# Base rows moved from GpSimd to VectorE, in a block of state-space mixer and token-routed attention

## The chip, the cores and the metric

One core of a Trainium2 chip runs the whole kernel, in one launch. The metric is the device time of that launch in microseconds (us), as the median of three runs. Five engines work side by side, each through its own list of instructions in order: TensorE (PE in the profile, its weight loads PEld), VectorE (DVE), ScalarE (ACT), GpSimd (POOL) and SyncE (SP), which issues most transfers. They meet only in semaphores: an instruction adds to one, another engine waits for a count.

## The reference

Eight sequences of 1024 tokens with 256 features each, all float32. For each sequence: a layer norm scaled and shifted by a condition, a state-space mixer, and a residual; then a second norm, a feed-forward layer that attends over 127 tokens picked by a router, and a second residual. Cut to what matters:

```python
h = layernorm(x) * (1 + ca) + sa
# the mixer
xm = silu(causal_conv(h @ Wx.T));  z = h @ Wz.T
B, C = xm @ Wb.T, xm @ Wc.T                      # 8 heads of 64 states
dt = softplus(xm @ Wdt.T + b_dt)
state_t = exp(dt_t * a) * state_{t-1} + (dt_t * B_t) x_t;  y_t = C_t . state_t
x = x + ga * ((groupnorm(y + d * xm) * silu(z)) @ Wout.T)
# the layer on 127 tokens of each sequence
h = layernorm(x) * (1 + cb) + sb
weights = h @ router_w + router_b
picked = the 127 tokens of largest weight, in the order of the sequence
q, k = rope(rmsnorm(h[picked]) @ wq), rope(... @ wk);  v = ... @ wv
a = softmax(q k^T / 4 + mask[picked, picked])    # 16 heads of 16
x1 = h[picked] + (a v) @ wo
x2 = x1 + gelu(rmsnorm(x1) @ w1) @ w2
out = h for tokens not picked, x2 * weight for the picked ones
x = x + gb * out
```

## The kernel before

The kernel works through the eight sequences, called batches 0 to 7, one at a time. Batch b's mixer (projections, convolution, the B and C products, dt, then a scan in eight chunks of 128 tokens) runs together with the feed-forward layer of batch b - 1, called f in the code, and this holds for batches 1 to 7; after batch 7 the layer of the last sequence runs alone (the tail). Each engine has a function `batch(b, f)` that writes out by hand, in one list, which steps of the mixer and of the layer alternate. Nothing plans at run time: the order in those lists and the semaphores set everything.

Banks of PSUM are handed round in two rings of four: `proj` for the mixer's products, `ffn` for the layer's. A `Ring` gives each job a bank; `full(b, job)` is the wait until TensorE has filled it, `read(b, job)` the wait until it has been emptied, `prev` until the job before it in the same bank has been emptied. So the order of the jobs in a ring and the order of TensorE's list belong together.

The B and C products are made by a scheme of seven products per half of the sequence (`bc_product`, its matmul in L1854). Products 5, 6, 7 and 4 take as their input sums of quarters of x, which GpSimd forms in `x_half_sums` (L671 to L689), four 128x512 instructions for each half, in one buffer for both halves. ScalarE copies products out of the banks (`bc_copy`), VectorE adds others (`bc_add`, L1273 to L1280).

Dt: TensorE's `dt_proj`, VectorE's `dt_rows` (L1292 to L1295, adds the bias), TensorE's `dt_cols` (L1872, turns them), VectorE's `dt_cols`, ScalarE's `softplus`, VectorE's `decay_steps` (L1305 to L1314), TensorE's running sums (`decay_sums`, L1879).

The layer, on VectorE: `ffn_norm` (the picked tokens), `ffn_mask`, `ffn_angles` (L1594 to L1607, eleven short instructions on 128x16 or less, linked by semaphores, from positions to the arguments of ScalarE's sine), `ffn_rope`, `ffn_scores` (L1633 to L1647: scale and mask, maximum, negation, for four groups of four heads), `ffn_probs` (L1649 to L1656), `ffn_x1`, `ffn_rest` (L1671 to L1676, four instructions). TensorE turns the probabilities in `ffn_AT` (L2128 to L2136), 127 of 128 columns, as the picked tokens are 127.

The base rows are what every token gets, picked or not: gb * h + x. ScalarE normalises the rows x into the tile `Mt` (`second_norm`, L888 to L895). `fold_base_rows` (L738, GpSimd) multiplies the condition's scale and shift by gb into two rows, and `base_rows` (L769, GpSimd) then does three 128x512 instructions, linked by semaphores, for each of four pairs of chunks: times the scale row, plus the shift row, plus x. SP stores each pair to the output (`base_stores`, L540). The same tile `Mt` first holds the one-hot rows and the mask of the layer, and later the masked scores of the scan, so `masked` (L1364) waits for the stores. The picked rows are scattered over the output last (`scatter`, L808). For the last batch a function `base` exists on VectorE (L1554) and on GpSimd (L756), each for two of its pairs.

GpSimd's list for a batch is: first x sums, gather of the picked tokens, two small powers for norms, second x sums, pads, folding, base rows, then `rest` (carry factors, scatter, decays of the scan).

Of the kernel before, what the change touches and what calls it, by code (L numbers as in the profile page):

```python
# [23 lines left out]
P = 128  # L24
# [22 lines left out]
BASE_ORDER = (2, 0, 1, 3)  # L47
TIE = 2.0 ** -126
CHAINS = {"A": 4, "V": 9, "D": 8, "S": 3, "G": 20, "R": 33}
# [72 lines left out]
def adaln_block(nc, x, wxT, wzT, wbT, wcT, wdtT, woT, cols, bdt, loga, mask, pos, rw, rb,  # L122
                wqkv, wo, w1, w2, lncols, cT, wmod, out):
    ctx = ExitStack()
    with ctx:
# [179 lines left out]
        def cg_(b):  # L305

            return CT[:, 1, 0, D:2 * D] if b == NB - 1 else hn

        def sg_(b):

            return CT[:, 1, 1, 0:D] if b == NB - 1 else x1s
# [91 lines left out]
        row_step = sig("base_row_step", 8)  # L403
# [47 lines left out]
        def J_P(half, p, g):  # L451
# [9 lines left out]
                     (J_P(1, 4, 1), 1), (J_P(1, 3, 1), 2)]  # L461
# [23 lines left out]
        def _(sp):  # L485
# [87 lines left out]
            for b in range(1, NB):  # L573
                x1_stores(b - 1)
                base_stores(b - 1, BASE_ORDER)
                carries(b)
                if b < NB - 1:
                    prefetch(b)
                out_weights(b)
                loads(b)  # L580
# [8 lines left out]
        def _(pool):  # L589
# [81 lines left out]
            def x_half_sums(b, half):  # L671
# [4 lines left out]
                if half:  # L676
                    pool.wait_ge(*proj.full(b, J_P(0, 4, 1)))
# [8 lines left out]
                g.tensor_tensor(t[:, 1], x22, t[:, 0], ALU.subtract).then_inc(x_summed, 1)  # L686
                g.tensor_tensor(t[:, 2], x22, x12, ALU.subtract).then_inc(x_summed, 1)
# [50 lines left out]
            def fold_base_rows(b):  # L738

                if b < NB - 1:  # L740
                    pool.wait_ge(*ffn.full(b, F_HNT))
# [26 lines left out]

            def base_rows(b):  # L769

                h2 = h2_(b)
                pool.wait_ge(base_rows_ready, at(base_rows_ready, b, 1))
                for i, j in enumerate(BASE_ORDER):
                    q = slice(2 * j, 2 * j + 2)
                    pool.wait_ge(hn2_ready, at(hn2_ready, b, 2 * i + 2))
                    g.tensor_tensor(h2[:, q, :], h2[:, q, :], cg_(b).unsqueeze(1).broadcast_to([P, 2, D]), ALU.mult
                                    ).then_inc(row_step, 1)
                    pool.wait_ge(row_step, at(row_step, b, 2 * i + 1))
                    g.tensor_tensor(h2[:, q, :], h2[:, q, :], sg_(b).unsqueeze(1).broadcast_to([P, 2, D]), ALU.add
                                    ).then_inc(row_step, 1)  # L780
                    pool.wait_ge(row_step, at(row_step, b, 2 * i + 2))
                    g.tensor_tensor(h2[:, q, :], h2[:, q, :], xr[:, q, :], ALU.add).then_inc(base_ready, 1)
# [49 lines left out]
            for b in range(1, NB):  # L832
                x_half_sums(b, 0)
                gather(b - 1)
                small_pow(b - 1, fv_ready, fr_ready, 0)
                small_pow(b - 1, fs_ready, frr_ready, 2)
                x_half_sums(b, 1)
                pads(b - 1)
                fold_base_rows(b - 1)
                base_rows(b - 1)  # L840
# [12 lines left out]
        def _(act):  # L853
# [221 lines left out]
            def batch(b, f, last=False):  # L1075
# [45 lines left out]
                if f is not None:  # L1121
                    ffn_v(f)
                    second_norm(f, BASE_ORDER)
# [21 lines left out]
                right_rows(b)  # L1145
                bc_copy(b, 1, 4, 1)
# [33 lines left out]
        def _(dve):  # L1180
# [413 lines left out]
            def ffn_angles(b):  # L1594
# [5 lines left out]
                chR(dve, b, v.tensor_scalar(trn[:, :, :], trn[:, :, :], ROUND, None, ALU.add))  # L1600
                chR(dve, b, v.tensor_scalar(trn[:, :, :], trn[:, :, :], -ROUND, None, ALU.add))
# [31 lines left out]
            def ffn_scores(b, groups):  # L1633

                dve.wait_ge(*ffn.read(b, F_MSEL))
                for r in groups:
                    q, h = F_SC + r, slice(4 * r, 4 * r + 4)
                    dve.wait_ge(*ffn.full(b, q))
                    if b == NB - 1:
                        dve.wait_ge(base_stored[r], at(base_stored[r], b, 16))  # L1640
                    v.scalar_tensor_tensor(scr[:, h, 0:NSEL],  # L1641
                                           ffn.bank(q)[:, :].rearrange("p (m n) -> p m n", m=4)[:, :, 0:NSEL],
                                           float(HD) ** -0.5, msel[:, 0:NSEL].unsqueeze(1).broadcast_to([P, 4, NSEL]),
# [728 lines left out]
```

## Time and profile before

| | us |
|---|---|
| median of three runs | 1365.9 (1363.39 to 1367.09) |
| the profiled execution, its own time | 1363.04 |
| its span, first to last instruction | 1361.3 |
| TensorE busy | 1275.1 (94% of the span) |
| VectorE busy | 996.1 (73%) |
| ScalarE busy | 683.4 (50%) |
| GpSimd busy | 561.1 (41%) |

TensorE's granted clock is 0.991 of full speed over the span. One batch takes some 159 us (batch 2 runs from 298.92 to 457.91); the tail takes the last 108 us. How to read the rows further down: in a timeline, the first number is the start in us from the span's start, the second the time from that start to the end of the last of the instructions merged in the row, then engine, source line, operation, result<-operands, shapes, and how many are merged; a bracket at the end gives the engine's idle time ahead of the row and what ended it. Durations of a long chain of matmuls overlap at their ends.

### The profile page before, as it was taken

How to read it: one execution, taken by the hardware profiler on the slowest of the kernel's cores; microseconds unless marked ns; L12 is line 12 of the kernel's file. 1: busy time of each engine (PE TensorE's matmuls, PEld its weight loads, DVE VectorE, ACT ScalarE, POOL GpSimd, SP SyncE). 2: the span in 40 equal slices, each digit the busy share in tenths (PEclk: the TensorE clock that was granted, in tenths of full speed). 3: DMA queues.
4: the chain of work that ended last, by engine and by line, in shares of the span. 5: the costliest groups of instructions: out<-in, count | busy, mean ns of one | idle time of the engine just before them, and what ended most of it. 6: DMA issues, size and time to landing. Idle time of an engine off the chain costs nothing.

```text
span 1361.3 us, 28821 instructions
## 1 busy us (share of the span) xinstructions
PE 1275.1 (94%) x11286; PEld 966.9 (71%) x11293; DVE 996.1 (73%) x2543; ACT 683.4 (50%) x1343; POOL 561.1 (41%) x607
## 2 busy tenths in 40 slices
PE   7998999999989999899999999899998997999985
PEld 3687667776878677786677768686777866777643
DVE  3737787687875788767876878757887679767672
ACT  4634544655465653645446454655536463463313
POOL 5216226361356324472263613653234622645130
PEclk9999999999999999999999999999999998999998
DMA  7005001330004100240013300032002400132010
GB/s 269 2 12 146 24 9 37 77 100 32 20 32 100 64 32 20 70 125 20 13 35 79 100 32 20 32 88 75 32 20 71 123 17 16 36 79 68 32 52 4
DMA packets 61783, 75.31 MB, mean 55 GB/s; under 512 B 8520, under 2 KB 48328, under 8 KB 61648
## 3 DMA queue, kind: packets, MB, share of 16 engines
q1 hardware_dynamic: 55632, 67.12, 16.8%
q0 software_dynamic: 6016, 6.35, 1.8%
q8 instruction: 90, 1.47, 0.4%
q14 instruction: 45, 0.37, 0.1%
HBM read 55.28 MB, written 18.11 MB: 54 GB/s over the span
## 4 chain that ended last, share of the span: by engine, by line
PE 68%; DVE 20%; issue 5%; DMA 3%; POOL 1%; ACT 1%; POOLq 0%; SPq 0%; DVEq 0%; ACTq 0%
PE ps L1821 16%; PE ps L1854 14%; PE ps L2026 8%; PE ps L1914 4%; PE ps L1962 3%; PE ps L2170 2%; DMA BT<-x 2%; PE ps L2180 2%; DVE xT L1262 2%; PE ps L1925 2%; PE ps L1904 2%; DVE mx L1646 2%; PE ps L2135 2%; PE ps L2101 2%; DVE EC L1641 1%
## 5 line engine op out<-in xcount | busy, mean ns | idle before, releaser
L1854 PE MATMUL ps<-hT,ws_s 128*128 128x256 f32 x896 | 204.8, 381 | 0.0
L1854 PEld LDWEIGHTS ps<-hT,ws_s 128*128 128x128 f32 x896 | 167.1, 190 | 21.8
L1262 DVE SCALAR_TENSOR_TENSOR xT<-xc,cols_s,xT 128x512 f32<-128x512 f32 x192 | 139.7, 774 | 2.3
L1371 DVE TENSOR_TENSOR Mt<-ps,Eg 128x512 f32<-128x512 f32 x128 | 82.3, 685 | 77.8 <-ACT Eg L978 55.9
L1854 PE MATMUL ps<-xT,wb_s 128*128 128x256 f32 x512 | 118.2, 385 | 3.2 <-ACT xT L921 3.2
L1821 PE MATMUL ps<-hT,wx_s 128*128 128x512 f32 x256 | 117.6, 603 | 3.0 <-ACT hT L877 3.0
L1821 PE MATMUL ps<-hT,wz_s 128*128 128x512 f32 x256 | 112.8, 593 | 0.1
L2026 PE MATMUL ps<-CT,xT 128*128 128x256 f32 x512 | 111.9, 379 | 0.9 <-DVE xT L1462 0.9
L1854 PEld LDWEIGHTS ps<-xT,wb_s 128*128 128x128 f32 x512 | 98.2, 193 | 20.3 <-issue 7.3
L2026 PEld LDWEIGHTS ps<-CT,xT 128*128 128x128 f32 x512 | 97.2, 190 | 17.8 <-issue 5.0
L989 ACT ACTIVATE XB<-ps 128x512 f32<-128x512 f32 x64 | 38.3, 598 | 110.7 <-PE ps L1925 110.7
L754 POOL TENSOR_TENSOR rstdb<-rstdb,mhalf 128x2 f32<-128x2 f32 x32 | 25.7, 802 | 163.8 <-DVE rstdb L1498 163.8
L1821 PEld LDWEIGHTS ps<-hT,wz_s 128*128 128x128 f32 x256 | 47.9, 190 | 55.4 <-issue 54.2
L1821 PEld LDWEIGHTS ps<-hT,wx_s 128*128 128x128 f32 x256 | 46.1, 190 | 53.3 <-issue 51.7
L705 POOL TENSOR_TENSOR EC<-EC,CT 128x512 f32<-128x512 f32 x64 | 79.9, 1276 | 0.6
L978 ACT ACTIVATE Eg<-ps 128x512 f32<-128x512 f32 x128 | 69.4, 595 | 19.7 <-PE ps L1950 19.6
L1962 PE MATMUL ps<-CT,BT 64*64 64x128 f32 x2048 | 67.2, 270 | 8.9 <-issue 8.0
L805 POOL TENSOR_TENSOR sm<-sm,mhalf 128x1 f32<-128x1 f32 x24 | 14.4, 600 | 147.5 <-DVE sm L1667 116.6
L711 POOL TENSOR_TENSOR xT<-xT,cols_s 128x512 f32<-128x512 f32 x64 | 67.2, 1051 | 12.5 <-PE ps L1925 11.9
L951 ACT ACTIVATE CT<-ps 128x512 f32<-128x512 f32 x64 | 37.9, 592 | 66.8 <-PE ps L1854 66.8
L1914 PE MATMUL ps<-Mt,XB 128*64 128x128 f32 x1024 | 70.3, 279 | 0.0
L1962 PEld LDWEIGHTS ps<-CT,BT 64*64 64x64 f32 x2048 | 57.9, 133 | 16.3 <-issue 10.7
(323 smaller groups left out, 2870.7 us busy)
## 6 DMA issues: line engine op xcount, KB each, us to landing
EC<-carry_scratch SPq DMA_DIRECT2D x32, 512.0 KB, 8.8
xr<-x SPq DMA_DIRECT2D x8, 1024.0 KB, 10.1
x_scratch<-xr SPq DMA_DIRECT2D x32, 256.0 KB, 2.1
BT<-x SPq DMA_DIRECT2D x7, 1024.0 KB, 6.0
out<-Mt SPq DMA_DIRECT2D x28, 256.0 KB, 2.1
CT<-woT SPq DMA_DIRECT2D x8, 512.0 KB, 6.4
modrow<-mod_scratch SPq DMA_DIRECT2D x8, 384.0 KB, 7.5
w_s<-w SPq DMA_DIRECT2D x2, 1024.0 KB, 12.8
```

The source lines that it names most:

```text
L705: g.tensor_tensor(s, s, CT[:, half, k, :], ALU.mult).then_inc(CE_ready, 1)
L711: g.tensor_tensor(s, s, cols_s[:, :, 5:6].broadcast_to([P, KC, P]), ALU.mult).then_inc(scaled_ready, 1)
L951: a.activation((BT if p in (2, 6) else CT)[:, half, 2 * g:2 * g + 2, quarter(0, p in (2, 4))], proj.bank(q)[:, :].rearrange("p (m n) -> p ...
L978: a.activation(Eg[:, s * HALF:(s + 1) * HALF], ps[s][:, :], ACT.Exp).then_inc(Eg_ready, 1)
L989: a.activation(XB[:, c % 2, 0, :], ps[6][:, :], ACT.Copy).then_inc(Xd_ready, 1)
L1262: ins = v.scalar_tensor_tensor(dst, xcv[:, m, half * HALF + tap:half * HALF + tap + HALF], cols_s[:, m, tap:tap + 1], dst, ALU.mult, ALU.add)
L1371: v.tensor_tensor(Mt[:, c % 2, s * HALF:(s + 1) * HALF], ps[2 + s][:, :], Eg[:, s * HALF:(s + 1) * HALF], ALU.mult).then_inc(Mt_ready, 1)
L1821: ins = t_.matmul(bank[:, :], w[:, k, m * P:(m + 1) * P], hT[:, k, half * HALF:(half + 1) * HALF], start=k == 0, stop=k == KD - 1)
L1854: ins = t_.matmul(proj.bank(q)[:, i * HALF // 2:(i + 1) * HALF // 2], w[:, k, m * P:(m + 1) * P], rhs[:, k, :], start=p in (1, 5) and i + ...
L1914: ins = t_.matmul(y_tile(k, slice(64 * hh, 64 * hh + 64)), XB[:, c % 2, 0, h * STATE:(h + 1) * STATE], Mt[:, c % 2, r * HALF + k * P:r * H ...
L1962: ins = t_.matmul(ps[2 + s][d, k * P:(k + 1) * P], BT[r, c // 4, k, o + d.start:o + d.stop], CT[r, c // 4, k, chunk(c)], start=True, stop= ...
L2026: ins = t_.matmul(ps[4 + j][:, i * D:(i + 1) * D], xT[:, k, t * P:(t + 1) * P], wog_s[:, k, :], start=k == 0, stop=k == KC - 1)
```

## The change

VectorE does the base rows of all batches but the last: its function `base` is called for pairs 0, 1 and 2 ahead of `ffn_scores` and for pair 3 ahead of the scan, after `ffn_rest`; GpSimd's `base_rows` is gone. The folded rows lie in the condition's own tile `modrow` and no longer in `hn` and `x1s`. ScalarE normalises pairs 0, 1 and 2 where it did all four, and pair 3 after `right_rows`; SP stores pair 3 after the carry's transfers. GpSimd's second x sums come in two parts, and the folding stands between them, with a wait for the finished angles; its pads move ahead of the two small powers. VectorE's angles are cut in two: `ffn_turns`, four instructions, then `dt_rows`, then the rest. The last two B and C products change places on TensorE, and VectorE's last addition stands ahead of `ffn_rest`. Scores and their turning take 128 columns in place of 127.

```diff
-CHAINS = {"A": 4, "V": 9, "D": 8, "S": 3, "G": 20, "R": 33}
+CHAINS = {"A": 4, "V": 9, "D": 8, "S": 3, "G": 20, "R": 41}
...
         def cg_(b):
-            return CT[:, 1, 0, D:2 * D] if b == NB - 1 else hn
+            return CT[:, 1, 0, D:2 * D] if b == NB - 1 else modrow[:, 1, :]
         def sg_(b):
-            return CT[:, 1, 1, 0:D] if b == NB - 1 else x1s
+            return CT[:, 1, 1, 0:D] if b == NB - 1 else modrow[:, 0, :]
...
-                     (J_P(1, 4, 1), 1), (J_P(1, 3, 1), 2)]
+                     (J_P(1, 3, 1), 2), (J_P(1, 4, 1), 1)]
...
# SyncE
-                base_stores(b - 1, BASE_ORDER)
+                base_stores(b - 1, (0, 1, 2))
                 carries(b)
+                base_stores(b - 1, (3,), 3)
...
# GpSimd
-            def x_half_sums(b, half):
+            def x_half_sums(b, half, f=None):
...
                 if half:
-                    pool.wait_ge(*proj.full(b, J_P(0, 4, 1)))
+                    pool.wait_ge(*proj.full(b, J_P(0, 5, 1)))
...
                 g.tensor_tensor(t[:, 1], x22, t[:, 0], ALU.subtract).then_inc(x_summed, 1)
+                if half and f is not None:
+                    fold_base_rows(f)
+                if half:
+                    pool.wait_ge(*proj.full(b, J_P(0, 4, 1)))
                 g.tensor_tensor(t[:, 2], x22, x12, ALU.subtract).then_inc(x_summed, 1)
...
             def fold_base_rows(b):
                 if b < NB - 1:
-                    pool.wait_ge(*ffn.full(b, F_HNT))
+                    pool.wait_ge(ang_ready, at(ang_ready, b, 1))
...
                 gather(b - 1)
+                pads(b - 1)
                 small_pow(b - 1, fv_ready, fr_ready, 0)
                 small_pow(b - 1, fs_ready, frr_ready, 2)
-                x_half_sums(b, 1)
-                pads(b - 1)
-                fold_base_rows(b - 1)
-                base_rows(b - 1)
+                x_half_sums(b, 1, b - 1)
                 rest(b, b - 1, last=b == NB - 1)
...
# ScalarE
-                    second_norm(f, BASE_ORDER)
+                    second_norm(f, (0, 1, 2))
...
                 right_rows(b)
+                if f is not None:
+                    second_norm(f, (3,))
                 bc_copy(b, 1, 4, 1)
...
# VectorE
-            def ffn_angles(b):
+            def ffn_turns(b):
                 dve.wait_ge(pos_loaded, at(pos_loaded, b, 16))
...
                 chR(dve, b, v.tensor_scalar(trn[:, :, :], trn[:, :, :], ROUND, None, ALU.add))
+
+            def ffn_angles(b):
                 chR(dve, b, v.tensor_scalar(trn[:, :, :], trn[:, :, :], -ROUND, None, ALU.add))
...
-                    v.scalar_tensor_tensor(scr[:, h, 0:NSEL],
...
+                    v.scalar_tensor_tensor(scr[:, h, :], ffn.bank(q)[:, :].rearrange("p (m n) -> p m n", m=4),
+                                           float(HD) ** -0.5, msel[:, :].unsqueeze(1).broadcast_to([P, 4, P]),
                                            ALU.mult, ALU.add).then_inc(ffn.drain(q), 1)
...
                 if f is not None:
-                    ffn_angles(f)
+                    ffn_turns(f)
                 dt_rows(b)
                 if f is not None:
+                    ffn_angles(f)
                     ffn_gate(f)
...
                 decay_steps(b)
                 if f is not None:
+                    base(f, 0, 0)
+                    base(f, 1, 1)
+                    base(f, 2, 2)
                     ffn_scores(f, (0, 1))
...
                 if f is not None:
-                    dve.wait_ge(base_ready, at(base_ready, f, 4))
                     ffn_x1(f)
+                bc_add(b, 1, 3, 1)
+                if f is not None:
                     ffn_rest(f)
+                    base(f, 3, 3)
                 else:
                     fold_ln()
-                bc_add(b, 1, 3, 1)
                 scan(b, last)
...
# TensorE
-                        ins = t_.matmul(ffn.bank(F_SC + r)[:, m * P:m * P + NSEL], qT[q, m, :], kT[q, m, 0:NSEL],
+                        ins = t_.matmul(ffn.bank(F_SC + r)[:, m * P:(m + 1) * P], qT[q, m, :], kT[q, m, :],
...
-                        ins = t_.transpose(bank[0:NSEL, m * P:(m + 1) * P], scr[:, 4 * r + m, 0:NSEL], ident[:, :])
+                        ins = t_.transpose(bank[:, m * P:(m + 1) * P], scr[:, 4 * r + m, :], ident[:, :])
...
+                bc_product(b, 1, 3, 1)
                 bc_product(b, 1, 4, 1)
-                bc_product(b, 1, 3, 1)
```

## Rows read from the trace of the kernel before

**Rows 1.** The page's engine table: busy us, share of the span, instructions.

```profile
PE 1275.1 (94%) x11286; PEld 966.9 (71%) x11293; DVE 996.1 (73%) x2543; ACT 683.4 (50%) x1343; POOL 561.1 (41%) x607
```

**Rows 2.** Waits of TensorE, whole span: waiting line, releaser: us, times, longest.

```profile
PE ps L1872 <- DVE xc L1294: 10.8, 7, 1.6
PE ps L1962 <- issue: 8.0, 7, 1.5
...
PE ps L2135 <- DVE EC L1654: 6.0, 8, 1.0
...
PE ps L1854 <- DVE CT L1279: 4.0, 6, 0.7
PE ps L1879 <- DVE xc L1311: 3.8, 7, 0.6
```

**Rows 3.** Timeline of TensorE, batch 2: start us, us, instruction, idle before it.

```profile
373.86 1.93 PE L1864 MATMUL ps<-xT,wdt_s 128*32 128x256 f32 x32
...
393.64 5.45 PE L1854 MATMUL ps<-hT,ws_s 128*128 128x256 f32 x24
...
404.27 3.11 PE L2135 MATMUL ps<-ident,EC 128*127 128x128 f32 x16 [0.81 <-DVE EC L1654]
...
417.84 3.84 PE L2170 MATMUL ps<-ftmp,w_s 128*128 128x128 f32 x32
```

**Rows 4.** Timeline of VectorE, the same batch.

```profile
374.06 1.10 DVE L1597 TENSOR_SCALAR ang<-invf,posf 128x16 f32<-128x16 f32 x1
...
379.46 0.48 DVE L1294 TENSOR_SCALAR xc<-ps,bdt_s 128x256 f32<-128x256 f32 x1
...
384.90 0.29 DVE L1631 COPY Sst<-ps 128x128 f32<-128x128 f32 x1 [0.37 <-PE ps L2090]
...
393.79 0.69 DVE L1641 SCALAR_TENSOR_TENSOR EC<-ps,Sst 128x508 f32<-128x508 f32 x1 [3.88 <-PE ps L2123]
...
395.23 1.28 DVE L1647 TENSOR_SCALAR mx<-mx 128x4 f32<-128x4 f32 x1
...
416.01 0.69 DVE L1279 TENSOR_TENSOR BT<-BT,ps 128x512 f32<-128x512 f32 x1
424.35 1.29 DVE L1371 TENSOR_TENSOR Mt<-ps,Eg 128x512 f32<-128x512 f32 x2 [7.65 <-ACT Eg L978]
```

**Rows 5.** Timeline of GpSimd, the same batch.

```profile
373.33 1.80 POOL L687 TENSOR_TENSOR hT<-xT 128x512 f32<-128x512 f32 x1
...
377.25 0.75 POOL L742 TENSOR_TENSOR ftmp<-modrow 128x256 f32<-128x256 f32 x1
...
384.67 1.28 POOL L776 TENSOR_TENSOR Mt<-Mt,ftmp 128x512 f32<-128x512 f32 x1 [5.99 <-ACT Mt L894]
```

**Rows 6.** Timeline of VectorE in the tail, where GpSimd is idle.

```profile
1304.16 1.42 DVE L1560 TENSOR_TENSOR EC<-EC,CT 128x512 f32<-128x512 f32 x2
...
1314.28 0.23 DVE L1597 TENSOR_SCALAR ang<-invf,posf 128x16 f32<-128x16 f32 x1
...
1316.01 0.17 DVE L1606 TENSOR_SCALAR ang<-ang 128x16 f32<-128x16 f32 x1
...
1325.80 0.69 DVE L1641 SCALAR_TENSOR_TENSOR EC<-ps,Sst 128x508 f32<-128x508 f32 x1
...
1327.32 0.69 DVE L1641 SCALAR_TENSOR_TENSOR EC<-ps,Sst 128x508 f32<-128x508 f32 x1
```

**Rows 7.** Timeline of ScalarE, batch 2.

```profile
384.96 3.06 ACT L894 ACTIVATE Mt<-xr,mrsb,rstdb 128x256 f32<-128x256 f32 x6 [0.43 <-PE ps L2090]
...
415.75 0.38 ACT L1064 ACTIVATE ftmp<-ps 128x256 f32<-128x256 f32 x1
```

**Rows 8.** TensorE's weight loads by form: count, busy us, mean ns.

```profile
L2135 PEld LDWEIGHTS ps<-ident,EC 128*127 128x127 f32 x128 | 16.6, 189 | 16.1 <-issue 16.1
...
L2112 PEld LDWEIGHTS ps<-ident,EC 128*128 128x128 f32 x64 | 7.3, 147 | 0.2 <-DVE Sst L1631 0.2
```

**Rows 9.** Stores of base rows, on the page: count, KB, us to landing.

```profile
out<-Mt SPq DMA_DIRECT2D x28, 256.0 KB, 2.1
```

More of the change, by code:

```diff
@@ L46 @@
 DT_FLOOR = 2.0 ** -60
-BASE_ORDER = (2, 0, 1, 3)
 TIE = 2.0 ** -126
-CHAINS = {"A": 4, "V": 9, "D": 8, "S": 3, "G": 20, "R": 33}
+CHAINS = {"A": 4, "V": 9, "D": 8, "S": 3, "G": 20, "R": 41}
 PER_BATCH = {}
@@ L402, in adaln_block @@
         base_step = sig("base_step", 8)
-        row_step = sig("base_row_step", 8)
         x1_stored = sig("x1_stored", 64)
@@ L767, in base @@
                 g.tensor_tensor(h2[:, q, :], h2[:, q, :], xr[:, q, :], ALU.add).then_inc(base_step, 1)
[L769 to L782, printed above, removed]
             def take_waits():
@@ L1640, in ffn_scores @@
                         dve.wait_ge(base_stored[r], at(base_stored[r], b, 16))
-                    v.scalar_tensor_tensor(scr[:, h, 0:NSEL],
-                                           ffn.bank(q)[:, :].rearrange("p (m n) -> p m n", m=4)[:, :, 0:NSEL],
-                                           float(HD) ** -0.5, msel[:, 0:NSEL].unsqueeze(1).broadcast_to([P, 4, NSEL]),
+                    v.scalar_tensor_tensor(scr[:, h, :], ffn.bank(q)[:, :].rearrange("p (m n) -> p m n", m=4),
+                                           float(HD) ** -0.5, msel[:, :].unsqueeze(1).broadcast_to([P, 4, P]),
                                            ALU.mult, ALU.add).then_inc(ffn.drain(q), 1)
@@ L1758, in _ @@
             ffn_gate(f)
+            ffn_turns(f)
             ffn_angles(f)
```

## The prediction, made before the changed kernel was run

> **What bounds the kernel now.** I read four views, each narrower than the last. The page's engine table comes first: TensorE is busy 1275.1 of 1361.3 us, so 86 us is the whole of its idle time and VectorE, with 996 us, is no bound by its sum [rows 1]. The view of waits, for TensorE alone, then says who ends that idle time. Five lines of it belong to the stretch that the change touches, each once per batch: dt rows late (10.8 us in 7 waits), the first scores of the scan (8.0), the turning of the probabilities (6.0 in 8, one of them in the tail), a bank that VectorE had not read (4.0 in 6), the running sums of dt (3.8) [rows 2]. The reader should see 7 waits each: batches 1 to 7, in which the feed-forward layer of the batch before runs between the mixer's products. What shortens these waits counts sevenfold; all batches have one shape, so I work in batch 2.
>
> The third view is VectorE's timeline there, and its point is durations. The instruction of L1597 on 128x16 takes 1.10 us, the four negated maxima of L1647 take 1.28 us; in the tail, with GpSimd idle, the same L1597 takes 0.23 us and the nine instructions from L1597 to L1606 run from 1314.28 to 1316.18, 1.90 us, against 374.06 to 379.46, where dt rows follow them, 5.4 us, in batch 2 [rows 4, 6]. The fourth view, GpSimd's timeline, shows what is different: its x sums (L687 at 373.33) lie over the angles, and its twelve base instructions, the first at 384.67 (1.28 us each), over the dt steps and the scores [rows 5]. So GpSimd's base rows, off the path themselves, lengthen VectorE's short instructions, on which TensorE waits.
>
> A rule of the Trainium skill fits this: SBUF — State Buffer, section Who interferes with whom, says that a VectorE instruction with two SBUF inputs and a GpSimd instruction that reads SBUF shut each other out. The trace agrees (1.10 against 0.23 us). The same rule speaks against the change, as the moved base instructions have two SBUF inputs: one that met a GpSimd instruction would cost 1.3 us more by it. I return to that as a rival.
>
> **The change, part by part, in batch 2.**
>
> *Dt rows between the angles, GpSimd's sums in two parts.* The first two sums stay where they are and end when L687 now begins, 373.3; the mask instruction ends at 373.9. The four instructions ahead of dt rows then take 4 x 0.21 = 0.85 us (1.90 / 9 each), to 374.8. The dt product ends at 375.79 [rows 3], so dt rows run at 375.8 in place of 379.46, 3.6 us earlier, where TensorE stands 10.8 / 7 = 1.54 us for them: that wait goes whole [rows 2]. The angles' other six end near 377.6, two us earlier than now. Only then does GpSimd fold the two base rows (0.75 each [rows 5]) and take its last two sums (1.28 each where nothing hinders, as the base instruction of the same size); they end near 377.6 + 1.5 + 2.6 = 381.7, and their product comes after the scores, past 391, so that hold costs nothing. From the other side: if the first sums slip over the four short instructions, these take 1.1 us each and the 1.54 us stays. GpSimd's two pads move ahead of a small power that waits for VectorE anyway: nothing, at worst their own 1.1 us.
>
> *Base rows by VectorE, three pairs ahead of the scores.* A pair is three 128x512 instructions. The tail has them on VectorE: 1.42 us for two, so 0.71 each and 2.14 a pair with its links, 6.4 us for three [rows 6]. Where do they fit? The selected mask is copied at 384.90 [rows 4]; with TensorE 1.54 us earlier that is 383.4 to 383.7. Four dt steps at some 0.23 (the unhindered small instruction) end near 384.6; the running sums then are ready before TensorE asks, so that its 3.8 / 7 = 0.54 us goes too. The three pairs end near 391.0. The scores, now taken at 393.79, will be there at 393.8 - 1.54 - 0.54 = 391.7. So the base rows fill VectorE's present wait (3.88 us [rows 4]) and what the dt steps give back, with 0.6 us to spare. Without that cover they cost up to 6.4 us a batch; beyond the spare each us is a us. ScalarE normalises three pairs at 0.51 an instruction [rows 7], 3.1 us from the selected mask on, always one pair ahead of VectorE.
>
> *Scores to probabilities.* VectorE's chain of scores begins at 393.79 [rows 4] and sets the pace until TensorE has turned the last group, at 404.27 + 3.11 = 407.4 [rows 3]. Undisturbed, one group of scores takes 1327.32 - 1325.80 = 1.52 us [rows 6], and two negations of 1.28 shrink to 0.17: 2.2 us. VectorE is then through two groups at 393.79 + 3.04 = 396.8 and stands 0.5 us for the product that it adds next (two of the three that run from 393.64 in 5.45 us [rows 3], so 397.3); 1.6 to 1.7 us is left. The wait for the bank (4.0 / 6 = 0.67 [rows 2]) lies inside this, not beside it.
>
> *128 keys.* One column in 128 is added to scores and turning, 4 elements in 512 for VectorE: under 0.02 us each. A load of 127 columns takes 189 ns, one of 128 columns 147 [rows 8]. Groups come at VectorE's pace, so only the last one's four count: 4 x 0.042 = 0.17 us. With the chain above, 1.8 us for this stretch. The Trainium skill, TensorE: Matmul & The Clock Gate, section on Fast Weight Load, gives a fast load to 128 columns only where the type is not fp32; by it these fp32 loads gain nothing and the total is 1.2 us less. The row says otherwise, and I take the row.
>
> *One pair ahead of the scan.* VectorE now adds the last B product at 416.01, behind the four instructions that close the layer, and the first scores of the scan stand 8.0 / 7 = 1.1 us for it [rows 2, 3]. With the product first on TensorE and the addition ahead of those four, that wait goes. What is late next is ScalarE: it takes two more normalisations (1.02 us) ahead of its copy of the turned rows, which ends at 416.13 now [rows 7], so 417.2; the product of L2170 that needs it starts at 417.84 now [rows 3]. It gains 0.64, not 1.1. The four closing instructions (2 us) and the fourth pair (2.14) then run in VectorE's wait of 7.65 us ahead of the first masked scores [rows 4]. SP issues that pair's store behind the carry's transfers, and no longer ahead of them; it lands 2.1 us after issue [rows 9], some 6 us before the second masked scores, which overwrite the rows, and the wait for the base rows ahead of the layer's residual is dropped.
>
> *Sum.* 1.54 + 0.54 + 1.8 + 0.64 = 4.5 us in each of 7 batches, 31.6 us. The tail keeps its order and gains 0.2. The profiled execution took 1363.04 us, so 1331.2; the median of the three runs lies 2.9 above it, which gives 1334.
>
> **The rivals.**
>
> *GpSimd still stands in the way.* The first sums slip over the turns, or the last two over the dt steps: terms one and two (2.1 us) stay, 2.4 x 7 = 17 us, 1349. For it: the margins are 0.6 and 1.7 us. Against it: the order is held by waits, not by chance.
>
> *Slower: base rows ahead of the scores at GpSimd's pace.* If VectorE did each at 1.28 + 0.07 (blocked, or paying for its two SBUF reads), nine take 12.1 us, 5.1 more than the 7.0 there is. The scores come 5.1 us late, against a gain of 4.5: 0.6 x 7 more than now, 1370. It decides from 1.28 us an instruction. Against it: 0.71 in the tail, and no GpSimd instruction lies in that stretch. By the skill's rule on the shared port it needs such an instruction.
>
> *Given back at the scan.* The fourth pair's store or the carry's transfers hold the scan where it is now, and all but 0.5 us a batch is lost: about 1363. The store would have to land 6 us later than its row says.
>
> *More than that.* ScalarE's two normalisations hide (0.45) and all sixteen turns count (0.67 for 0.17): 5.4 x 7 = 38 us, 1328.
>
> **How the numbers follow.** Forecast 0.66, with a range of its own of 1329 to 1341 (each term off by a fifth, or the 1.8 down to 1.0); GpSimd in the way 0.14; slower 0.05; given back 0.06; more 0.09. The range from 1325 to 1350 holds the forecast, the better case and the first rival, and leaves out the last ones. A change under 0.3% (4 us, the spread of the runs shown) can't be told from none: that is the case given back, 0.06. Faster: 0.66 + 0.14 + 0.09 = 0.89; slower 0.05.
>
> **What would show it.** In the changed profile L1597 and its followers take about 0.2 us, TensorE's waits for dt rows, for the running sums and ahead of the first scores are gone, VectorE's base instructions take 0.7 us each and end before the scores come, the turns load in some 145 ns, and a new wait of under 0.5 us for ScalarE's copy stands ahead of L2170's product. A batch takes 154.5 us in place of 159. I am wrong if the scores find VectorE still in the base rows, if the last sums lie over the dt steps, or if the second masked scores wait for a store.

## The result, and the profile after

The changed kernel takes 1331.81 us (median, 1330.82 to 1333.47) beside 1365.38 us for the kernel before (1363.39 to 1367.09) on the same chip: ratio 0.9756, 95% interval 0.9739 to 0.9773. Forecast was 1334, in a range from 1325 to 1350. The profiled execution took 1330.82 us, its span 1329.1, which is 32.2 us less than the span before. Run once more among the experiments, the kernel took 1333.23 us (0.9757, 0.9724 to 0.9790).

The page's engine table of the changed kernel, to be read against [rows 1]:

```profile
PE 1268.6 (95%) x11293; PEld 965.1 (73%) x11293; DVE 990.4 (75%) x2627; ACT 681.8 (51%) x1343; POOL 452.4 (34%) x523
```

VectorE got 84 instructions more (2543 to 2627) and yet 6 us less of busy time, because its short ones are no longer stretched. GpSimd lost 109 us of work. TensorE's idle time fell from 86.2 to 60.5 us.

TensorE's waits in the changed kernel (line, releaser: us, times, longest), against [rows 2]:

```profile
PE ps L2130 <- DVE EC L1643: 7.4, 32, 0.4
...
PE ps L2165 <- ACT ftmp L1050: 2.8, 8, 0.5
```

Four of the five waits of [rows 2] are gone from batches 1 to 7: dt rows, the bank, the first scores of the scan, and the running sums (one of 0.4 us is left, in batch 0, and was there before). The fifth grew, from 6.0 us in 8 waits to 7.4 in 32: TensorE now waits once for each group of probabilities, 0.41 us for the first and 0.18 for the next three. So a larger sum in this view is not a worse stretch; the timeline has to say when it ends. L2165 is the new wait that the prediction named: one of the 8, of 0.5 us, is the tail's and was there before, so 2.3 / 7 = 0.33 us.

TensorE in batch 2 of the changed kernel, against [rows 3] (start us, us, instruction, idle before it):

```profile
373.25 0.38 PE L1867 MATMUL ps<-ident,xc 128*128 128x128 f32 x2
...
384.88 1.17 PE L2118 MATMUL ps<-EC 32*128 32x128 f32 x32
...
395.30 0.63 PE L2130 MATMUL ps<-ident,EC 128*128 128x128 f32 x4 [0.41 <-DVE EC L1643]
...
398.19 1.89 PE L1849 MATMUL ps<-hT,ws_s 128*128 128x256 f32 x8
...
408.04 3.84 PE L2165 MATMUL ps<-ftmp,w_s 128*128 128x128 f32 x32 [0.33 <-ACT ftmp L1050]
```

VectorE in the same stretch, against [rows 4]:

```profile
368.94 0.23 DVE L1585 TENSOR_SCALAR ang<-invf,posf 128x16 f32<-128x16 f32 x1
...
370.80 0.48 DVE L1282 TENSOR_SCALAR xc<-ps,bdt_s 128x256 f32<-128x256 f32 x1 [1.20 <-PE ps L1859]
...
373.93 1.31 DVE L1291 SCALAR_TENSOR_TENSOR xc<-xc 128x64 f32<-128x64 f32 x1
...
379.29 1.42 DVE L1548 TENSOR_TENSOR Mt<-Mt,modrow 128x512 f32<-128x512 f32 x2 [0.22 <-ACT Mt L880]
...
384.85 0.69 DVE L1550 TENSOR_TENSOR Mt<-Mt,xr 128x512 f32<-128x512 f32 x1
386.14 0.69 DVE L1631 SCALAR_TENSOR_TENSOR EC<-ps,Sst 128x512 f32<-128x512 f32 x1 [0.60 <-PE ps L2118]
...
387.59 0.17 DVE L1636 TENSOR_SCALAR mx<-mx 128x4 f32<-128x4 f32 x1
...
390.02 0.69 DVE L1267 TENSOR_TENSOR CT<-CT,ps 128x512 f32<-128x512 f32 x1 [0.75 <-ACT CT L937]
...
407.53 1.42 DVE L1548 TENSOR_TENSOR Mt<-Mt,modrow 128x512 f32<-128x512 f32 x2
...
414.56 1.29 DVE L1359 TENSOR_TENSOR Mt<-ps,Eg 128x512 f32<-128x512 f32 x2 [4.88 <-ACT Eg L964]
```

The base rows run from 379.29 to 385.54, 6.25 us where 6.4 was worked out, and VectorE then stands 0.60 us for the scores: the predicted margin of 0.6. The angle instruction of L1585 takes 0.23 us where L1597 took 1.10, the negation 0.17 where it took 1.28 (in before the first two of the four negations took 1.28 and 1.25 us, the other two 0.17 already; the prediction reads 1.28 for all four, but its sum counts two). The fourth pair runs inside the wait ahead of the masked scores.

A period, from the start of one out product to the next, sums it up. The chain of waits has these starts for batch 2, the first fence of before, the second of after:

```profile
315.91 13.81 PE ps L2026 x64
474.90 13.81 PE ps L2026 x64
```

```profile
310.78 13.81 PE ps L2021 x64
465.11 13.81 PE ps L2021 x64
```

So 158.99 us became 154.33. The seven periods gain 4.21, 4.66, 4.48, 4.39, 4.63, 4.87 and 3.89 us, together 31.1; the tail gains 0.15. The remaining 0.9 us lies ahead of the first out product, which starts between 153.8 and 157.3 us in the kernels of this study, though they share the code ahead of it: I count it as scatter. Within batch 2, counted from the start of the out product:

| TensorE reaches | before | after | gained up to there | this step | forecast |
|---|---|---|---|---|---|
| turning of dt | 64.18 | 62.47 | 1.71 | 1.71 | 1.54 |
| scores | 76.62 | 74.10 | 2.52 | 0.81 | 0.54 |
| first product after the turned probabilities | 91.31 | 87.41 | 3.90 | 1.38 | 1.8 |
| product behind the turned rows (L2170, now L2165) | 101.93 | 97.26 | 4.67 | 0.77 | 0.64 |
| next out product | 158.99 | 154.33 | 4.66 | 0.0 | 0 |

### The profile page after: what moved, and what is told of

The parts are those of the page before. It is cut to its first block, busy times and chain, and to the rows that moved or that the text cites. A ratio compares the mean times of both kernels' runs of the same rounds, so it can differ in the third digit from the quotient of the medians.

```text
span 1329.1 us, 28855 instructions
## 1 busy us (share of the span) xinstructions
PE 1268.6 (95%) x11293; PEld 965.1 (73%) x11293; DVE 990.4 (75%) x2627; ACT 681.8 (51%) x1343; POOL 452.4 (34%) x523
## 4 chain that ended last, share of the span: by engine, by line
PE 76%; DVE 12%; ACT 5%; DMA 3%; issue 2%; POOL 1%; POOLq 0%; SPq 0%; DVEq 0%; ACTq 0%
PE ps L1849 21%; PE ps L1816 16%; PE ps L2021 8%; PE ps L1909 4%; PE ps L1957 3%; PE ps L2165 2%; PE ps L2175 2%; PE ps L1920 2%; PE ps L1899 2%; DVE EC L1643 2%; ACT xc L954 2%; DMA BT<-x 2%; PE ps L2096 2%; PE ps L1972 2%; PE ps L1929 1%
## 5 line engine op out<-in xcount | busy, mean ns | idle before, releaser
L1849 PE MATMUL ps<-hT,ws_s 128*128 128x256 f32 x896 | 204.7, 381 | 0.0
L1849 PEld LDWEIGHTS ps<-hT,ws_s 128*128 128x128 f32 x896 | 167.2, 190 | 21.9
L1849 PE MATMUL ps<-xT,wb_s 128*128 128x256 f32 x512 | 118.6, 386 | 3.4 <-ACT xT L907 3.4
L1849 PEld LDWEIGHTS ps<-xT,wb_s 128*128 128x128 f32 x512 | 98.4, 194 | 20.8 <-issue 7.6
L937 ACT ACTIVATE BT<-ps 128x512 f32<-128x512 f32 x64 | 37.9, 592 | 64.3 <-PE ps L1849 64.3
L913 ACT ACTIVATE zs<-ps 128x512 f32<-128x512 f32 x64 | 36.9, 595 | 63.1 <-PE ps L1816 63.1
```

The source lines that it names most:

```text
L937: a.activation((BT if p in (2, 6) else CT)[:, half, 2 * g:2 * g + 2, quarter(0, p in (2, 4))], proj.bank(q)[:, :].rearrange("p (m n) -> p ...
L1849: ins = t_.matmul(proj.bank(q)[:, i * HALF // 2:(i + 1) * HALF // 2], w[:, k, m * P:(m + 1) * P], rhs[:, k, :], start=p in (1, 5) and i + ...
```

## The experiments

The diffs go from the changed kernel to the experiment. A period is the mean of the first six; the changed kernel's is 154.82 us, that of before 159.36.

**The same kernel again.** No edit; the yardstick for the three that follow.

> The changed kernel once more, beside the next three, for their comparison. All theories: 1332 us, ratio 0.975 to 0.977 to the kernel before, a batch of 154.3 to 155.2 us in the trace.

Measured: 1333.23 us, ratio 0.9757 (0.9724 to 0.9790), period 154.78.

**Dt rows between the angles, and the sums in two parts.** Each undone alone, then both.

```diff
 # angles whole, ahead of dt rows
                     ffn_turns(f)
+                    ffn_angles(f)
                 dt_rows(b)
-                if f is not None:
-                    ffn_angles(f)
```

```diff
 # second x sums in one piece, folding behind them
-                if half and f is not None:
-                    fold_base_rows(f)
...
                 g.tensor_tensor(t[:, 3], x21, t[:, 1], ALU.subtract).then_inc(x_summed, 1)
+                if half and f is not None:
+                    fold_base_rows(f)
```

> The changed kernel with all ten angle instructions ahead of the dt rows again. Theory (it is GpSimd's sums over the angles that made the dt rows late, and either half of this part alone removes that): undisturbed, ten instructions take 2.1 us from 368.8 and end at 370.9, when the dt product is just there (370.65), and TensorE asks for the turned rows only at 373.25: no wait, 1332 us, at most 0.1 us a batch lost. Rival (the cut in the angles is what brought the 1.54 us): the wait ahead of the turning of dt comes back, 7 x 1.5 = 11 us, 1343; if both halves share it, 1338.

> The changed kernel with GpSimd's second x sums in one piece again, the folding after them; the cut in the angles stays. Theory: the four instructions ahead of the dt rows are hindered again (0.9 to 1.2 us each in place of 0.2), the dt rows end near 372.6, still ahead of 373.25: 1332 us, no wait of TensorE for them. Rival (the hold on GpSimd brought the gain): 1.54 us a batch come back, 1343; shared, 1338.

> Both undone: sums in one piece and all ten angle instructions ahead of the dt rows, base rows still on VectorE. Theory: the hindered angles take 5.4 us again, the dt rows come 1.5 to 1.7 us late for TensorE in each of 7 batches: 1343 to 1344 us. Rival (that stretch has slack since the base rows left GpSimd, so that the wait is absorbed later): 1332 to 1335.

Measured: 1333.13 us (0.9769, 0.9746 to 0.9793), 1332.76 (0.9766, 0.9742 to 0.9790), and both together 1332.88 (0.9774, 0.9745 to 0.9804); periods 154.98, 154.96 and 154.79. The first two cost nothing, as I expected. The third I expected to bring the wait for dt rows back, and it did not. The time is that of the rival (1332 to 1335), but not its mechanism: TensorE has no idle time ahead of the turning of dt in any batch, so nothing is absorbed later. TensorE in batch 2, then VectorE with both undone:

```profile
371.25 0.41 PE L1867 MATMUL ps<-ident,xc 128*128 128x128 f32 x2
```

```profile
366.89 1.10 DVE L1585 TENSOR_SCALAR ang<-invf,posf 128x16 f32<-128x16 f32 x1
368.03 1.22 DVE L1586 SCALAR_TENSOR_TENSOR trn<-ang,phase 128x16 f32<-128x16 f32 x1
369.29 0.18 DVE L1588 TENSOR_SCALAR trn<-trn 128x16 f32<-128x16 f32 x1
369.50 0.17 DVE L1591 TENSOR_SCALAR trn<-trn 128x16 f32<-128x16 f32 x1
369.71 0.60 DVE L1593 SCALAR_TENSOR_TENSOR ang<-trn,ang 128x16 f32<-128x16 f32 x3
...
370.63 0.48 DVE L1282 TENSOR_SCALAR xc<-ps,bdt_s 128x256 f32<-128x256 f32 x1
```

GpSimd there:

```profile
367.92 1.30 POOL L690 TENSOR_TENSOR hT<-xT,hT 128x512 f32<-128x512 f32 x1
370.80 0.73 POOL L745 TENSOR_TENSOR modrow<-modrow 128x256 f32<-128x256 f32 x1 [1.58 <-DVE ang L1596]
```

And VectorE in before at the same place, just behind the first row of [rows 4]:

```profile
375.20 1.22 DVE L1598 SCALAR_TENSOR_TENSOR trn<-ang,phase 128x16 f32<-128x16 f32 x1
376.45 0.89 DVE L1600 TENSOR_SCALAR trn<-trn 128x16 f32<-128x16 f32 x1
377.38 0.65 DVE L1601 TENSOR_SCALAR trn<-trn 128x16 f32<-128x16 f32 x1
378.06 1.07 DVE L1603 SCALAR_TENSOR_TENSOR ang<-trn,ang 128x16 f32<-128x16 f32 x3
```

GpSimd's pads at that time:

```profile
376.31 0.55 POOL L800 MEMSET EC<- 128x512 f32 x1
376.77 0.54 POOL L801 MEMSET ftmp<- 128x512 f32 x1
```

The sums hinder two angle instructions in both kernels, 1.10 and 1.22 us. But in before GpSimd goes on at once with these two pads and the folding (L742 at 377.25 [rows 5], L743 at 377.94), and they stretch the next ones by 0.71, 0.48 and 0.47 us, 1.66 together: the size of the 1.54 us wait. With both edits undone GpSimd stands idle there, as its pads are done earlier and its folding waits for the angles. So neither the place of dt rows nor the split of the sums was needed to remove the wait, and by these rows those two moves removed it. No run undoes the pads' move or the folding's wait, so this second half rests on the two traces, and their shares stay open.

**Base rows back on GpSimd.** All four pairs, in the changed order; ScalarE normalises all four early, SP stores them in one row, and everything else is as changed.

```diff
+                for i, j in enumerate((0, 1, 2, 3)):
...
+                    g.tensor_tensor(h2[:, q, :], h2[:, q, :], cg_(b).unsqueeze(1).broadcast_to([P, 2, D]), ALU.mult
...
+                base_rows(b - 1)
                 rest(b, b - 1, last=b == NB - 1)
...
-                    base(f, 0, 0)
-                    base(f, 1, 1)
-                    base(f, 2, 2)
                     ffn_scores(f, (0, 1))
...
                     ffn_rest(f)
-                    base(f, 3, 3)
```

> The changed kernel with the base rows of all four pairs back on GpSimd, after its x sums, ScalarE normalising all four pairs early and the stores in one row; angles, sums, keys and the order of the last products as changed. Theory (GpSimd's reading hinders VectorE's short instructions between scores and probabilities): the negated maxima take about 1.28 us again, 2.6 to 3.7 us a batch, less 0.3 as ScalarE's late normalisation is gone: 1350 to 1356 us. Rival (the dt part of the change brought the gain, the base rows' engine is of no account): 1330 to 1334.

Measured: 1345.72 us, 0.9873 (0.9846 to 0.9900), period 157.06. The direction is the theory's, but the cost is 2.24 us a period where more was expected. VectorE there, the first and the second negation:

```profile
389.40 0.89 DVE L1650 TENSOR_SCALAR mx<-mx 128x4 f32<-128x4 f32 x1
...
391.63 0.17 DVE L1650 TENSOR_SCALAR mx<-mx 128x4 f32<-128x4 f32 x1
```

Of the four negations the first and the third are hindered, 0.89 and 0.97 us in place of 0.17: 1.52 us together. Through it TensorE waits 1.61 us for the first group, and this has a price of its own. TensorE behind that wait, then the table by stretch of the same kernel (stretch, length, busy time and count of PE, PEld, DVE, ACT and POOL, granted clock, share and rate of the transfers):

```profile
398.62 0.63 PE L2140 MATMUL ps<-ident,EC 128*128 128x128 f32 x4 [1.61 <-DVE EC L1657]
...
401.98 2.47 PE L1859 MATMUL ps<-hT,ws_s 128*128 128x256 f32 x8
```

```profile
397.00:399.40 2.40, 0.64 (x5) 0.42 (x4) 2.31 (x7) 2.40 (x12) 0.00 (x0) 1.00 0.31 109
399.40:402.00 2.60, 2.57 (x13) 2.16 (x14) 2.49 (x9) 2.00 (x4) 0.00 (x0) 0.56 0.01 3
```

TensorE was busy 0.64 of 2.40 us, and in the next 2.6 us the granted clock is 0.56, near the lower of its two levels, 1.2 of 2.4 GHz. The eight products that start at 401.98 take 2.47 us, in the changed kernel 1.89 (at 398.19). In batch 2 L2175, the L2165 of the changed kernel, comes 2.15 us later behind the out product: 1.52 of stretched negations and 1.03 of clock (0.46 from VectorE's last division to the next product, 0.57 in that product), less 0.4, as the wait for ScalarE's copy is gone. Six of the seven batches have this slower product (2.47 to 2.75 us), one does not (1.89).

One term is not tested by this run. In before GpSimd took pair 2 first, which ScalarE normalised early (from 383.44), and began 0.23 us ahead of the mask's copy [rows 4, 5]; here pair 0 is first, GpSimd begins at 381.14, 1.29 us behind that copy, and the dt steps are over (0.2 us each). So the running sums don't wait, and the share of the base rows in that wait rests on the traces of before and after alone.

**All four pairs ahead of the scores.**

```diff
                     base(f, 2, 2)
+                    base(f, 3, 3)
                     ffn_scores(f, (0, 1))
...
                     ffn_rest(f)
-                    base(f, 3, 3)
```

ScalarE normalises all four early here too, and SP stores them in one row.

> The changed kernel with the fourth pair ahead of the scores too (ScalarE normalises all four early, stores in one row). Theory (three pairs fill VectorE's free time up to 0.6 us, each further us is a us): the scores start 2.06 - 0.6 = 1.45 us later on VectorE; ScalarE's late normalisation gives back 0.4: 1.0 us a batch, 1339 us. Rival (the base rows ahead of the scores are hidden in any case): 1329, as only the 0.4 us is left.

Measured: 1338.79 us, 0.9806 (0.9784 to 0.9828), period 156.08, 1.26 us more. VectorE there shows no idle time ahead of the scores:

```profile
390.17 0.68 DVE L1628 SCALAR_TENSOR_TENSOR EC<-ps,Sst 128x512 f32<-128x512 f32 x1
```

The fourth pair takes 2.05 us (388.12 to 390.17) and had 0.60 of room, so the scores are taken some 1.45 us late, of which the period shows 1.26, with the wait for ScalarE's copy ahead of the turned rows' product (0.33 us) given back; 1.0 a period and 1339 were expected. Three pairs is what fits.

**GpSimd kept busy during VectorE's base rows.** 20 multiplications that read SBUF (the diff), or in their place 40 memsets (`g.memset(x1s, 0.0)`) that only write; the results are used by nobody. VectorE waits for the last of them ahead of `ffn_x1`, long after they end; all else is the changed kernel.

```diff
+                for i in range(20):
+                    g.tensor_tensor(x1s, wz_s[:, 0, 0:D], wz_s[:, 1, 0:D], ALU.mult).then_inc(extra_done, 1)
+                    pool.wait_ge(extra_done, at(extra_done, b - 1, i + 1))
```

> The changed kernel with 20 linked 128x256 multiplications of two weight rows added to GpSimd behind its x sums, their result used by nobody, over the stretch of the base rows and the scores. Theory (a VectorE instruction with two SBUF inputs and a GpSimd instruction that reads SBUF shut each other out): the base instructions go from 0.71 to 1.3 us or more each, the scores come 5 us late or more: 1367 to 1390 us. Rival (the base rows are bound by VectorE alone, GpSimd is of no account to them): 1332 to 1340, 0.71 us each.

> The same with 40 linked memsets of 128x256 in place of the multiplications: GpSimd writes and reads nothing. Theory: the base instructions stay at 0.71 us; only copies and one-input instructions with scalars are hindered, each by at most one memset (about 0.4 us): 1332 to 1338. Rival (any GpSimd instruction shuts VectorE out): as with the multiplications, 1355 us or more.

Measured: 1360.6 us beside the multiplications (0.9973, 0.9961 to 0.9985; period 158.61), 1331.62 beside the memsets (0.9758, 0.9729 to 0.9788; period 154.72). VectorE, GpSimd, TensorE and the table by stretch, with the multiplications:

```profile
387.24 2.35 DVE L1553 TENSOR_TENSOR Mt<-Mt,modrow 128x512 f32<-128x512 f32 x2
389.63 1.10 DVE L1555 TENSOR_TENSOR Mt<-Mt,xr 128x512 f32<-128x512 f32 x1
...
394.05 0.68 DVE L1636 SCALAR_TENSOR_TENSOR EC<-ps,Sst 128x512 f32<-128x512 f32 x1
```

```profile
380.72 19.63 POOL L830 TENSOR_TENSOR ftmp<-wz_s 128x256 f32<-128x256 f32 x20
```

```profile
398.65 3.68 PE L1855 MATMUL ps<-xT,ws_s 128*128 128x256 f32 x8 [2.81 <-DVE CT L1272]
```

```profile
397.00:400.00 3.00, 1.34 (x3) 1.17 (x4) 2.18 (x5) 2.35 (x11) 2.69 (x5) 0.78 0.00 0
400.00:404.00 4.00, 4.00 (x14) 3.05 (x14) 3.39 (x9) 3.59 (x17) 0.35 (x1) 0.74 0.00 0
```

And with the memsets:

```profile
379.22 1.41 DVE L1552 TENSOR_TENSOR Mt<-Mt,modrow 128x512 f32<-128x512 f32 x2
```

```profile
374.21 14.68 POOL L829 MEMSET ftmp<- 128x256 f32 x40
```

Beside reading GpSimd instructions a base instruction takes 1.1 to 1.2 us in place of 0.71 (the first two, 0.9 on average), and the nine end after the scores have come, which VectorE takes 3.5 us later behind the out product than in the changed kernel; beside writing ones it keeps its 0.71. (The pads are writing ones too and did stretch L1600, but that is a TENSOR_SCALAR; beside the memsets one TENSOR_SCALAR of the dt steps takes 0.39 in place of 0.19.) So the mechanism of the rival *base rows ahead of the scores at GpSimd's pace* is real, and the change escapes it only because GpSimd has nothing to read there. Its price was short of the 1.28 us from which I had it turn into a loss: even so hindered the kernel is not slower than before, and under the 1367 us from which I expected it. A part of the price is TensorE's clock: behind the wait of 2.81 us the stretches up to 404.00 show 0.78 and 0.74, and eight products take 3.68 us, in the changed kernel 1.89 (at 391.27). The Trainium skill, SBUF — State Buffer, section Who interferes with whom, says that a VectorE instruction with two SBUF inputs contends with a GpSimd instruction that reads SBUF and not with one that only writes; these two runs agree, and so does the two-input L1598 of before, 1.22 us against 0.17 for the same instruction now (the prediction's example, L1597, has one tensor and one column as inputs). In the same section a lock of this pair lets the second one fully block until the first is done; the rows of before fit that, as L1597 ends at 375.16 and L1598 at 376.42, each 0.03 us behind GpSimd's instruction over it (375.13 and 376.39). With the multiplications both sides lose, VectorE's 0.71 becoming 1.1 to 1.2 and each multiplication 0.98 on average (19.63 / 20), 0.72 at the least.

**ScalarE's order.** The copy of product 7 ahead of the first exponentials, alone, and with the fourth pair's normalisation behind the copy of the turned rows.

```diff
 # one: ahead of the exponentials
-                if f is not None:
-                    ffn_softmax(f, (0,))
...
-                    ffn_softmax(f, (1, 2))
+                    ffn_softmax(f, (0, 1, 2))
 # two, added to one
                 right_rows(b)
-                if f is not None:
-                    second_norm(f, (3,))
...
                     ffn_hnbT(f)
+                    second_norm(f, (3,))
```

> The changed kernel with one exchange on ScalarE: its copy of product 7 (second half, first bank) goes ahead of the first four exponentials, as VectorE's next addition stood 0.75 us for that copy. Theory: VectorE then waits for product 5 alone, until 389.5 in place of 390.0 of batch 2, and the turning of the probabilities comes 0.4 to 0.5 us earlier: 3 us less than the changed kernel, 1328.5, ratio 0.973. Rival (the exponentials, 0.5 us later, become the late ones): 1332.

> The same, and ScalarE normalises the fourth pair after its copy of the turned rows, where TensorE stood 0.33 us for that copy. Theory: 0.35 us a batch more, 1326 us, ratio 0.971. Rival (the table load for the next function, or the fourth pair, comes late for the scan): no better than the first exchange alone, 1328.5 to 1332.

Measured: 1331.08 us (0.9764, 0.9744 to 0.9784; period 154.46) and 1328.81 (0.9736, 0.9722 to 0.9751; period 154.16). In the trace both gain, 0.36 and 0.66 us a period. In VectorE's timeline of the second the product now ends the wait, which shrank from 0.75 to 0.48; in TensorE's the wait ahead of L2165 is gone:

```profile
390.25 0.69 DVE L1264 TENSOR_TENSOR CT<-CT,ps 128x512 f32<-128x512 f32 x1 [0.48 <-PE ps L1846]
```

```profile
407.88 3.84 PE L2162 MATMUL ps<-ftmp,w_s 128*128 128x128 f32 x32
```

I had expected 1328.5 and 1326 us. By time only the second stands apart a little: its interval overlaps that of the changed kernel by its upper end. It is the best version of the study, some 3 us below the changed kernel.

**127 keys again, and the old order ahead of the scan.**

```diff
 # 127 keys
-                    v.scalar_tensor_tensor(scr[:, h, :], ffn.bank(q)[:, :].rearrange("p (m n) -> p m n", m=4),
+                    v.scalar_tensor_tensor(scr[:, h, 0:NSEL],
+                                           ffn.bank(q)[:, :].rearrange("p (m n) -> p m n", m=4)[:, :, 0:NSEL],
...
-                        ins = t_.transpose(bank[:, m * P:(m + 1) * P], scr[:, 4 * r + m, :], ident[:, :])
+                        ins = t_.transpose(bank[0:NSEL, m * P:(m + 1) * P], scr[:, 4 * r + m, 0:NSEL], ident[:, :])
```

```diff
 # old order
-                     (J_P(1, 3, 1), 2), (J_P(1, 4, 1), 1)]
+                     (J_P(1, 4, 1), 1), (J_P(1, 3, 1), 2)]
...
-                bc_add(b, 1, 3, 1)
                 if f is not None:
                     ffn_rest(f)
-                    base(f, 3, 3)
...
+                bc_add(b, 1, 3, 1)
+                if f is not None:
+                    base(f, 3, 3)
...
+                bc_product(b, 1, 4, 1)
                 bc_product(b, 1, 3, 1)
-                bc_product(b, 1, 4, 1)
```

> The changed kernel with 127 columns in scores and turning again. Theory of the row (a load of 127 columns takes 189 ns, of 128 columns 147, and only the last group counts): 0.17 us a batch and in the tail, 1.2 to 1.4 us more, 1333, at the edge of what can be told; in the trace the loads take 189 ns. Rival (the type allows no faster load at 128 columns): no difference in the loads, 1332.

> The changed kernel with the last two products, and VectorE's last addition, in the old order (the addition behind the four closing instructions). Theory: the first scores of the scan wait 1.1 us for the addition again, of which 0.9 is not hidden by ScalarE's copy: 6 us more, 1338. Rival (ScalarE's copy is the bound there in any case): 1332 to 1333.

Measured: 1331.72 us with 127 keys (0.9764, 0.9744 to 0.9785; period 154.81, as with 128) and 1338.89 with the old order (0.9815, 0.9801 to 0.9829). The loads of the turned probabilities, after first, then 127 keys (count, busy us, mean ns):

```profile
L2130 PEld LDWEIGHTS ps<-ident,EC 128*128 128x128 f32 x128 | 13.4, 140 | 15.5 <-issue 15.5
```

```profile
L2131 PEld LDWEIGHTS ps<-ident,EC 128*127 128x127 f32 x128 | 16.6, 189 | 13.0 <-issue 13.0
```

The records differ as [rows 8] said, 140 against 189 ns, and the time does not follow. The weight loads of the last group show why, after first:

```profile
397.69 0.42 PEld L2130 LDWEIGHTS ps<-ident,EC 128*128 128x128 f32 x4 [0.39 <-issue]
```

```profile
395.61 0.52 PEld L2131 LDWEIGHTS ps<-ident,EC 128*127 128x127 f32 x4 [0.29 <-issue]
```

Four loads of 189 ns take 0.52 us and not 0.76: they overlap, so the four save 0.10 and not 0.17. From VectorE's last division to the next product of TensorE it is 0.61 us with 128 keys (397.58 to 398.19) and 0.65 with 127 (395.50 to 396.15), 0.04 us a batch, which no time of this kernel can show.

With the old order TensorE waits again ahead of the scan's first scores:

```profile
PE ps L1958 <- issue: 7.3, 7, 1.0
```

That part is worth 0.77 us a period (155.59) and 5 to 7 us in all.

## Why the prediction was right, and where it was not

- *The views and the stretch.* Seven batches of one shape, 31.1 us of the 32.2 in seven periods, and nothing given back in the scan: the rival *Given back at the scan* falls, as the fourth pair ends at 409.67, VectorE still waits 4.88 us for the masked scores, and the 4.67 us gained ahead of the scan are 4.66 at the next out product. *More than that* falls too: TensorE waited 0.33 us for ScalarE's copy, and the loads of the turning gave 0.04.
- *Dt rows, 1.54.* The size came (1.71), the cause did not: that part of the time is right by luck. The prediction credits the place of dt rows and the split of the sums; either or both can go without loss. (The angles are nine instructions and a cast, ten and not the eleven told above.) What held TensorE, by the traces, was GpSimd's pads and folding behind the sums; the prediction priced the pads' move at "nothing, at worst their own 1.1 us" and counted no gain for the folding's wait. The same step explains why the rival *GpSimd still stands in the way* could not come true as told: where the sums did lie over the turns, no wait came. The second sums now stretch an instruction of `dt_cols` (L1291, 1.31 us at 373.93), unforeseen, but VectorE's next product comes only then.
- *The running sums, 0.54, and the base rows.* Gained 0.81; three pairs fit with 0.60 us to spare, and the run with four pairs lost what the margin says. Waits list idle time alone; with each of these two waits 0.2 to 0.3 us more went. The rows show most of it: without a wait the next product starts 0.16 us before the one ahead of it ends (373.25 against 371.52 + 1.89 for the product ahead of the turning of dt), and a wait takes this overlap away.
- *Scores to probabilities, 1.8.* The term that was mis-sized: 1.38. It allowed VectorE 0.5 us for the added product; the row at 390.02 has 0.75, and names ScalarE's copy, queued behind four exponentials. With the copy first the wait is 0.48 and ends on the product, and the turning starts without the 0.41 us wait. Of the missing 0.42 us 0.25 is this copy (0.75 against 0.5) and 0.13 the loads below.
- *128 keys, 0.17.* Failed: 0.04. The difference of two mean records was multiplied by four, as if the loads followed one another. The Trainium skill, TensorE: Matmul & The Clock Gate, section Weight-path perf modes — Fast Weight Load (FWL) and DoubleRow, sees no gain from it in fp32; the loads of the turning speak against it (140 against 189 ns), other fp32 loads of 128 columns do not (L1849, 190 ns), and the time of the kernel, unchanged, agrees.
- *One pair ahead of the scan, 0.64.* 0.77, with the wait of 0.33 us for ScalarE's copy that was named, and the old order costs the 0.77 a period again.
- *The sum.* 4.67 against 4.52 in batch 2: errors of +0.17, +0.27, -0.42 and +0.13 nearly cancel, so the total is closer than its terms.

## What to carry to other kernels

When VectorE's short instructions take five times their usual time, look at what GpSimd runs over each of them: not the longest GpSimd work but the one behind which TensorE waits is the one to move, and undoing parts of a change shows which it was. Work moved onto a busy engine fits exactly up to its wait; measure the room in the trace (0.60 us here) and place the rest beyond. Durations of loads that overlap are not a sum, and a wait's price can go beyond its length when the clock falls behind it, which it did behind some waits here and not behind others.

## What the runs showed of the hardware that was not expected

- A wait of TensorE of 1.61 us cost more than itself: the granted clock in the 2.6 us behind it was 0.56, and eight products took 2.47 us in place of 1.89. This came in six of seven batches, and behind the wait of 2.81 us beside the multiplications in five of seven. In the kernel before, no such loss shows at the wait of 0.81 us in [rows 3] (the products behind it took 1.89), nor at that of 1.54 us ahead of the turning of dt (the eight behind it took 2.75, as in the changed kernel). So the length of the wait does not settle it; what does, these runs leave open.
- A base instruction beside reading GpSimd work took 1.1 to 1.2 us in place of 0.71, while short ones (128x16, some 0.2 us) beside GpSimd's 128x512 sums were stretched to 1.10 and 1.22 us, until 0.03 us behind the end of the GpSimd instruction: the short ones lose by far the larger share.
- Weight loads overlap one another: four records of 189 ns span 0.52 us.
